# Key norms and router logits as 128x64 products over block-diagonal columns, in newly ordered instruction streams

## The diff under test

There are two parts. The norms and the router logits of a set were 16 products each, with 64 rows contracted; they become 8 products each, with 128 rows contracted against columns that are zero for the other half. The results of both halves then lie side by side in one bank, and the VectorE instructions that read them are adapted. `half_ones` and `w_router` were block-diagonal already. The second part is another order of the calls in the lists of all engines but SyncE; the number of calls stays the same. Among these is `seat_gelu(0)`, which stood last but one in the list of ScalarE and now stands between `move_z(0, 0)` and `move_t(0, 0)`.

```diff
@@ norms
-                    for a, b in CROSS:
-                        last = mm(bank(q, a)[dup[b], c:c + 1], Q[q].kk2[dup[a], chunk_b(c, b)], half_ones[dup[a], a:a + 1], start=True, stop=True)
+                    for b in range(2):
+                        last = mm(bank(q, 0)[dup[b], 2 * c:2 * c + 2], Q[q].kk2[:, chunk_b(c, b)], half_ones, start=True, stop=True)
@@ router
-                    for a, b in CROSS:
-                        last = mm(bank(q, 2 + a)[dup[b], c * EXPERTS:(c + 1) * EXPERTS], Q[q].xnT[dup[a], chunk_b(c, b)],
-                                  w_router[dup[a], EXPERTS * a:EXPERTS * (a + 1)], start=True, stop=True)
+                    for b in range(2):
+                        last = mm(bank(q, 2)[dup[b], 2 * c * EXPERTS:2 * (c + 1) * EXPERTS], Q[q].xnT[:, chunk_b(c, b)], w_router, start=True, stop=True)
@@ key_norms (VectorE)
-                ts(Q[q].st[:, 2, :].rearrange("p (c a) -> p a c", a=2), pair(q, 0, 0, NCH), 1e-24, 4.0, ALU.max, ALU.mult).then_inc(S[q]["kk_max"], 1)
+                ts(Q[q].st[:, 2, :], bank(q, 0)[:, 0:GROUPS], 1e-24, 4.0, ALU.max, ALU.mult).then_inc(S[q]["kk_max"], 1)
@@ top_experts (VectorE)
-                step(q, 1, tt(L.rearrange("p (c a) e -> p a c e", a=2), pair(q, 2, 0, NCH * EXPERTS).rearrange("p a (c e) -> p a c e", c=NCH),
-                              router_b.rearrange("p (a e) -> p a e", a=2).unsqueeze(2).broadcast_to([P, 2, NCH, EXPERTS]), ALU.add))
+                step(q, 1, tt(L, bank(q, 2)[:, 0:GROUPS * EXPERTS].rearrange("p (g e) -> p g e", e=EXPERTS),
+                              router_b[:, 0:EXPERTS].unsqueeze(1).broadcast_to([P, GROUPS, EXPERTS]), ALU.add))
@@ list of TensorE, where the experts of set 0 begin
             router(0)
+            up(0, 0)
             chunk_o(1, 2)
             chunk_r(1, 3)
-            up(0, 0)
+            chunk_sa(1, 3)
+            up(0, 1)
+            chunk_o(1, 3)
             residual_rows(1)
-            chunk_sa(1, 3)
-            chunk_o(1, 3)
-            up(0, 1)
             gates(0)
             up(0, 2)
             down(0, 0)
             head_norm(1)
             down(0, 1)
+            up(0, 3)
             out_proj(1)
-            up(0, 3)
             down(0, 2)
@@ list of TensorE, its first part
             conv(1, 1, range(2, 4))
+            keep_warm(1, 1, FILL)
+            keep_warm(1, 1, FILL)
             turn_x1(0)
-            keep_warm(1, 1, FILL)
             centre_h(1)
@@ list of ScalarE
             move_z(0, 0)
+            seat_gelu(0)
             move_t(0, 0)
...
             gelu(1, 14)
-            seat_gelu(0)
             gelu(1, 15)
```

More of the change, by code:

```diff
@@ L356, in _ @@
             build_bases(0)
+            build_bases(1)
             rsqrt(0, "ln1")
@@ L361, in _ @@
             inverse_norms(1)
-            build_bases(1)
             bonus_keys(1)
@@ L370, in _ @@
             add_gated(0, 3)
-            add_gated(1, 1)
             add_gated(0, 4)
-            add_gated(1, 2)
             add_gated(0, 5)
             add_gated(0, 6)
+            add_gated(1, 1)
+            add_gated(1, 2)
             add_gated(1, 3)
@@ L785, in _ @@
             conv(0, 0, range(0, 2))
+            conv(0, 1, range(0, 2))
             conv(0, 0, range(2, 4))
-            conv(0, 1, range(0, 2))
             conv(0, 1, range(2, 4))
+            conv(1, 0, range(0, 2))
+            conv(1, 0, range(2, 4))
+            late_weights(0)
+            centre_h(0)
             conv(1, 2, range(0, 3))
[L790 to L793, removed]
             conv(1, 2, range(3, 5))
@@ L803, in _ @@
             project_r(0)
-            keep_warm(1, 1, FILL)
+            turn_x1(1)
             norms(0)
-            turn_x1(1)
             project_v(0)
@@ L811, in _ @@
             turn_inverse_norms(0)
+            project_r(1)
+            bonus_rows(0)
+            project_vb(0)
             project_g2(0)
-            project_vb(0)
             norms(1)
-            bonus_rows(0)
-            project_r(1)
             scores(0, 0)
@@ L840, in _ @@
             level_t(0, 2)
+            scores_n(1)
             level_z(0, 3)
-            scores_n(1)
+            x_first(1)
+            level_y(1, 0)
             level_y(0, 4)
             level_t(0, 3)
-            x_first(1)
-            level_y(1, 0)
+            level_z(1, 0)
+            chunk_r(0, 0)
             level_z(0, 4)
-            chunk_r(0, 0)
-            level_z(1, 0)
+            hat(1, 0)
+            level_t(1, 0)
+            level_y(1, 1)
             chunk_sa(0, 0)
-            hat(1, 0)
+            chunk_o(0, 0)
             chunk_state(0, 0)
-            chunk_o(0, 0)
-            level_y(1, 1)
+            level_z(1, 1)
             chunk_r(0, 1)
-            level_t(1, 0)
             chunk_sa(0, 1)
[L858 to L863, removed]
             level_t(1, 1)
             hat(1, 1)
+            chunk_state(0, 1)
+            chunk_o(0, 1)
+            level_y(1, 2)
+            chunk_r(0, 2)
+            chunk_sa(0, 2)
+            level_z(1, 2)
             chunk_state(0, 2)
@@ L869, in _ @@
             chunk_sa(0, 3)
-            level_z(1, 2)
+            level_y(1, 3)
             chunk_o(0, 3)
-            level_y(1, 3)
             level_t(1, 2)
+            residual_rows(0)
             level_z(1, 3)
-            residual_rows(0)
             level_y(1, 4)
@@ L910, in _ @@
             down(0, 3)
+            up(0, 5)
             turn_xn(1)
-            up(0, 5)
+            down(0, 4)
             router(1)
+            up(0, 6)
             up(1, 0)
-            up(0, 6)
+            down(0, 5)
             up(1, 1)
-            down(0, 4)
             up(0, 7)
+            down(0, 6)
+            gates(1)
             up(1, 2)
-            gates(1)
-            down(0, 5)
             down(1, 0)
+            gated_biases(0, 0)
             up(1, 3)
             down(1, 1)
-            down(0, 6)
+            down(0, 7)
             down(1, 2)
-            gated_biases(0, 0)
             up(1, 4)
             down(1, 3)
-            down(0, 7)
+            up(1, 5)
             down(1, 4)
-            up(1, 5)
-            gated_biases(0, 1)
-            gather(0, 0)
             up(1, 6)
@@ L938, in _ @@
             down(1, 6)
+            gated_biases(0, 1)
+            gated_biases(1, 0)
+            gather(0, 0)
             gather(0, 1)
-            gated_biases(1, 0)
             down(1, 7)
@@ L1113, in _ @@
             square(0, "ln1", D ** -0.5)
+            late_weights(0)
             move_sum(1)
-            late_weights(0)
             tokens(1)
@@ L1123, in _ @@
             square_k(0)
-            decay_sum(0)
             projected_k(0)
             move_x1(1)
+            decay_sum(0)
             projected_r(0)
             projected_v(0)
-            rise(0)
             projected_w1(1)
@@ L1133, in _ @@
             projected_g(0, 1)
+            projected_w2(1)
+            rise(0)
+            square_k(1)
+            projected_r(1)
             projected_a(1)
-            square_k(1)
-            projected_w2(1)
+            projected_vb(0)
+            key_factor(1)
+            move_g(0)
+            projected_k(1)
             decay_sum(1)
[L1138 to L1141, removed]
             projected_v(1)
-            projected_k(1)
             projected_g(1, 0)
+            projected_g(1, 1)
             move_first(0)
-            projected_g(1, 1)
-            move_z(0, 0)
             rise(1)
             decay(1)
+            move_z(0, 0)
+            seat_gelu(0)
             move_t(0, 0)
             move_hat(0, 0)
+            move_g(1)
+            move_z(0, 1)
             projected_vb(1)
-            move_z(0, 1)
-            move_g(1)
             move_hat(0, 1)
@@ L1159, in _ @@
             move_z(0, 3)
+            move_first(1)
             move_t(0, 3)
-            move_first(1)
+            move_z(1, 0)
             move_z(0, 4)
             move_r(0, 0)
-            move_z(1, 0)
             move_hat(1, 0)
+            move_t(1, 0)
             move_r(0, 1)
-            move_t(1, 0)
             move_z(1, 1)
-            move_r(0, 2)
             move_t(1, 1)
             move_hat(1, 1)
+            move_r(0, 2)
+            move_z(1, 2)
             move_r(0, 3)
-            move_z(1, 2)
             square(0, "gn", D ** -0.5)
@@ L1177, in _ @@
             move_t(1, 3)
+            move_z(1, 4)
             move_r(1, 0)
-            move_z(1, 4)
             square(0, "ln2", ((1 + LN_EPS) / D) ** 0.5)
@@ L1183, in _ @@
             ffn_affine(0)
+            gelu(0, 0)
             move_r(1, 3)
-            gelu(0, 0)
+            gelu(0, 1)
             gate_tanh(0)
+            gelu(0, 2)
             square(1, "gn", D ** -0.5)
-            gelu(0, 1)
-            gelu(0, 2)
             move_gates(0)
@@ L1193, in _ @@
             gelu(0, 5)
+            gelu(0, 6)
             square(1, "ln2", ((1 + LN_EPS) / D) ** 0.5)
-            gelu(0, 6)
```

(62 more changed lines are left out.)

## The program it belongs to

```python
h = _L0_tok_ref(x, filt, W_k, b_k)              # windows of 8 rows, relu
h = h + attention(_layernorm(h))
h = h + experts(_layernorm(h))

# in attention
kk = k * k_k
kk = kk / jnp.maximum(jnp.linalg.norm(kk, axis=-1, keepdims=True), 1e-12)
k = k * (1.0 + (a - 1.0) * k_a)
def step(S, inp):                                # over the tokens
    r_t, dec_t, k_t, v_t, kk_t, a_t = inp
    b_t = kk_t * a_t
    sa = jnp.einsum('bvk,bk->bv', S, -kk_t)
    S = S * dec_t[:, None, :] + sa[:, :, None] * b_t[:, None, :] + v_t[:, :, None] * k_t[:, None, :]
    return (S, jnp.einsum('bvk,bk->bv', S, r_t))

# in the experts
logits = jnp.einsum('bsd,de->bse', xn, Wr) + br
top_vals, top_idx = jax.lax.top_k(logits, 2)
w = jax.nn.softmax(top_vals, axis=-1)
for e in range(8):
    y_e = gelu(xn @ W1[e] + b1[e]) @ W2[e] + b2[e]
    y = y + y_e * w_full[..., e, None]
```

## The kernel as it stood

| what | value |
|---|---|
| median of 3 runs | 138.02 us |
| the profiled execution | 138.07 us |
| its span, the slowest core | 136.3 us |
| spans of the eight cores | 133.7 to 136.3 us |
| TensorE (PE) busy | 118.4 us, 87% |
| VectorE (DVE) busy | 73.6 us, 54% |
| ScalarE (ACT) busy | 67.0 us, 49% |
| GpSimd (POOL) busy | 39.1 us, 29% |
| share of PE in the chain of waits that ended last | 74% |

### One profiled run, no edit

How to read it: one execution, slowest core, us unless ns; L and a number is a source line. 1 busy time by engine, 2 the same in 40 slices (tenths; PEclk the granted TensorE clock), 3 DMA queues, 4 the chain that set the end, 5 groups by cost and what they waited for, 6 DMA issues and landing times.

```text
span 136.3 us, 6089 instructions; the slowest of 8 cores (133.7 to 136.3 us)
## 1 busy us (share of the span) xinstructions
PE 118.4 (87%) x2774; PEld 81.1 (60%) x2774; DVE 73.6 (54%) x155; ACT 67.0 (49%) x128; POOL 39.1 (29%) x68
## 2 busy tenths in 40 slices
PE   0299998999998999798998788969899999999980
PEld 0267765262475559687886766843656357795660
DVE  0332134979988897752433555574954853461450
ACT  4101355698945784335434350369257766435600
POOL 8103040643480600000000404004078000798330
PEclk9999999999999999999999999999999999999999
DMA  3980000500030000000000000000000000000004
GB/s 105 182 257 18 5 0 0 171 5 0 5 142 19 10 0 5 5 0 5 5 5 5 5 0 5 5 5 0 5 0 5 0 0 7 5 0 5 5 5 154
DMA packets 2090, 3.94 MB, mean 29 GB/s; under 512 B 144, under 2 KB 1168, under 8 KB 2064
## 3 DMA queue, kind: packets, MB, share of 16 engines
q1 hardware_dynamic: 2064, 3.55, 8.7%
HBM read 3.02 MB, written 0.52 MB: 26 GB/s over the span
## 4 chain that ended last, share of the span: by engine, by line
PE 74%; DVE 10%; ACT 6%; DMA 3%; issue 2%; POOL 1%; SPq 0%; DVEq 0%; ACTq 0%
PE psum L748 11%; PE psum L430 10%; PE psum L735 10%; PE psum L387 8%; PE psum L595 4%; DMA late<-in_x 3%; PE psum L611 3%; PE psum L462 3%; PE psum L558 2%; PE psum L439 2%; PE psum L776 2%; PE psum L762 2%; PE psum L671 1%; PE psum L472 1%; PE psum L658 1%
## 5 line engine op out<-in xcount | busy, mean ns | idle before, releaser
L332 POOL TENSOR_TENSOR st<-st,minus_half 128x8 f32<-128x8 f32 x6 | 10.3, 1711 | 53.6 <-DVE st L1245 53.6
L349 POOL TENSOR_TENSOR kT<-kT,early 128x512 f32<-128x512 f32 x12 | 15.1, 1275 | 18.2 <-DVE early L1425 17.9
L1101 ACT ACTIVATE early<-psum,rest 128x512 f32<-128x512 f32 x24 | 15.3, 690 | 3.8 <-PE psum L735 3.8
L735 PE MATMUL psum<-staged_hats,w_up 64*64 64x512 f32 x128 | 16.8, 605 | 0.1
L1425 DVE TENSOR_TENSOR early<-psum,conv_sum_gate 128x512 f32<-128x512 f32 x14 | 9.7, 690 | 10.9 <-PE psum L748 9.6
L748 PEld LDWEIGHTS psum<-rest,early 128*64 128x64 f32 x384 | 12.1, 138 | 5.7 <-issue 4.0
L748 PE MATMUL psum<-rest,early 128*64 128x64 f32 x384 | 13.3, 224 | 0.2 <-DVE kT L1425 0.2
L430 PE MATMUL psum<-late,w_step 128*64 128x248 f32 x32 | 5.6, 498 | 5.8 <-DMA late<-in_x 5.8
L1339 DVE TENSOR_TENSOR gate_rows<-psum,rest 128x512 f32<-128x512 f32 x10 | 6.9, 689 | 4.1 <-PE psum L595 4.1
L1076 ACT COPY aT_XT<-psum 128x512 f32<-128x512 f32 x8 | 4.7, 586 | 6.8 <-PE psum L387 6.8
L430 PEld LDWEIGHTS psum<-late,w_step 128*64 128x64 f32 x32 | 3.2, 179 | 7.1 <-issue 5.8
(11 more groups left out here) (210 smaller groups left out, 271.5 us busy)
## 6 DMA issues: line engine op xcount, KB each, us to landing
front<-in_front SPq DMA_DIRECT2D x1, 577.5 KB, 8.4
rest<-in_rest SPq DMA_DIRECT2D x1, 568.0 KB, 3.8
late<-in_x SPq DMA_DIRECT2D x2, 256.0 KB, 5.4
late<-in_x SPq DMA_DIRECT2D x1, 512.0 KB, 7.6
w_up<-in_up SPq DMA_DIRECT2D x1, 512.0 KB, 3.6
out<-sq_y SPq DMA_DIRECT2D x2, 256.0 KB, 2.9
first<-in_first SPq DMA_DIRECT2D x1, 268.0 KB, 3.3
```

The costliest lines, as they stand in the source:

```text
L332: nc.gpsimd.tensor_tensor(Q[q].st[:, 1, :], Q[q].st[:, 0, :], minus_half[:], ALU.pow).then_inc(S[q]["norm_rstd"], 1)
L349: nc.gpsimd.tensor_tensor(t.acc[:], t.acc[:], t.product[:, e % 2, :], ALU.add).then_inc(S[q]["added"], 1)
L735: last = mm(bank(q, k)[dup[b], :], w_up[dup[a], e, b * HALF:(b + 1) * HALF], Q[q].xnT[dup[a], :], start=True, stop=True)
L1101: activation(Q[q].hid[e % HID_SLOTS][a], bank(q, UP_BANKS[n % len(UP_BANKS)]), ACT.Gelu, bias=b_up[:, e:e + 1]).then_inc(S[q]["act_done"], 1)
```

## Forecast, written ahead of the run

The prediction took TensorE to bound the kernel; -0.7 us from the order around the first Gelu, -0.2 from the products and -0.2 from other moves made about 1.1 us less: 136.9 us, between 135.3 and 138.8 us.

## Measured

New time over old: 1.016, so slower.

The changed kernel takes 140.27 us, the median of 10 runs (139.85 to 140.41); the kernel before took 137.88 us in the same session (10 runs). The ratio is 1.016, with a 95% interval of 1.0136 to 1.0184: slower by 2.4 us by the medians, 2.2 us by the ratio, which is taken over all runs and not from the two medians. The profiled execution has a span of 138.3 us on its slowest core (136.8 to 138.3 us over the cores). One execution of a later kernel ran in a slower state, with a granted clock of 0.83 on two cores, and is left out of its median.

What follows compares the result with a forecast made beforehand.

Steps and rivals of the forecast that it cites:

- TensorE bounds the kernel: Whole kernel: TensorE is busy 118.4 of 136.3 us, so the end moves with its work and its earlier pauses.
- the new products hardly lessen the work: Norms and router on TensorE: each of four groups stays near 0.5 us, 0.1 us saved on each; counted as -0.2 us.
- the table load of Gelu is hidden near 46 us: ScalarE, inverse of set 0: most of the 1.28 us load hides in gaps; first Gelu starts near 89.7, not 91.03 us.
- the pause before `chunk_o(1, 3)` is filled: TensorE, before `chunk_o(1, 3)`: `up(0, 1)`, now placed ahead of it, fills about 1.0 us of a 1.23 us pause.
- this term, forecast at -0.7 us: TensorE, around the first Gelu: 1.0 us filled, up to 0.7 us given back before `head_norm(1)`, 0.35 us filled by `up(0, 3)`.
- the other moves in the levels and chunks: Levels and chunks: the remaining reordered calls together save 0.2 us on balance.
- The other side: Set 0 levels: table load adds 1.28 us, `keep_warm` before `centre_h(1)` 0.2, Gelu gains nothing: 139.2 us; slower by over 0.5%: 0.18.

## Review

### Why the prediction was wrong

The prediction said 136.9 us, in a range of 135.3 to 138.8 us; measured are 140.27 us against 137.88 us, slower by 1.6%, where it forecast about 1.1 us less.

The main cause of the measured outcome is that the new orders put three VectorE instructions beside two-input instructions of GpSimd, which hold them. The scan of set 0 grew from 1.22 to 2.29 us, and two router steps of set 1 from about 0.2 to 1.01 and 1.27 us, on all 8 cores. With the three GpSimd instructions beside them cut to 8 columns and every list left as it is, the changed kernel took 137.7 us for 140.3 us; the same cut took 0.2 us from the kernel before. A fourth instruction, `written_keys(1)` beside `bonus_keys(1)`, grew from 0.68 to 1.33 us and did so with the cut too, so it costs little or nothing. The Trainium skill, GPSIMD Engine Reference, section Specifications, states that VectorE and GpSimd share their SBUF interfaces and contend when VectorE runs in a two-port mode or has two inputs in SBUF. The trace agrees: the scan and the comparison of the router (the step of 1.01 us) have two inputs in SBUF and were held, while VectorE's 128x512 multiplications of a PSUM bank by the gates kept their 0.69 us beside GpSimd's additions. The step of 1.27 us has one input; that it ran in a two-port mode is not shown.

The steps of the prediction, one by one:

- That TensorE bounds the kernel, and that the end moves with its pauses: right. Its two new pauses, 0.81 us before the turned inverse norms and 1.06 us before the gates of set 1, stand behind the held instructions and are gone when GpSimd's work is cut.
- That the new products hardly lessen the work (0.1 us saved on each of four groups allowed): near, with the wrong sign. A router group of 16 records with 128 rows took 0.58 us for the 0.49 us of 32 records with 64 rows; with the new products alone it took 0.57 us, and a group of norms 0.56 us for 0.57 us.
- That the table load of Gelu is hidden near 46 us and the pause before `chunk_o(1, 3)` is filled: right. The load ran at 48.21 us, and the pause fell from 1.23 to 0.29 us; of that, 0.41 us came back before `head_norm(1)`, for which up to 0.7 us were allowed. From the last `chunk_sa` of set 1 to the third `down` of set 0 TensorE needs 9.3 us for 10.2 us, so this term, forecast at -0.7 us, measured -0.9 us.
- "the other moves in the levels and chunks I count as -0.2 on balance": this is the step that failed. It gives no reason for the -0.2 us, and the sum has no term at all for what VectorE and GpSimd do side by side in the front part and in the experts of set 1; the runs showed about 1.8 us lost there. The scan went from before the second set's token steps to behind them, where `bonus_keys(0)` of GpSimd runs; `top_experts(1)` and `top_gates(1)` went between the weighted outputs, each of which releases an addition of GpSimd. Both could have been read from the full diff beside the trace of before, where a pow of GpSimd that overlaps the scan takes 2.49 us, where most others take 1.64 us.
- The other side, given as 139.2 us by the table load on the chain of levels and a `keep_warm`: wrong in its mechanism (and its terms of 1.28 and 0.2 us on 138.0 us make 139.5 us). The load is hidden, and `centre_h(1)` starts only 0.2 us later.

A second loss was not thought of. The new norms take 64 instructions out of TensorE's stream ahead of the first scores, and in the shorter stream it pauses more at fixed instructions without a semaphore that it waits for: 0.13 us a core in the kernel before, 0.88 us in the changed one. With the new products alone, in the old orders, the kernel took 140.1 us, and TensorE's work was 1.1 us longer; with 64 dummy instructions ahead of it, it was as long as before. The length does not account for all of the 2.4 us of that kernel. On one profiled core a pause of 1.29 us was followed by windows with a granted clock of 0.74 and 0.83, though another core paused for 1.35 us and kept its clock, and the time is that of the slowest of eight cores; how much that makes over all runs was not taken apart.

That these pauses are TensorE waiting for its own instructions is the reading that fits, though no run moved such a transfer by itself. All 79 of them in the traces of the nine kernels stand whole multiples of 256 instructions apart, and each ends 1.25 to 1.58 us after a packet of 16 KB of the DMA queue of the kind instruction. Why a packet comes late for one core and not for the next stays open. The profile has the DMA queue of the kind instruction with 22 packets and 0.36 MB before and 21 packets and 0.34 MB after, some 16 KB each. The Trainium skill, Runtime: NRT & Kernel Launch, section Instruction fetch mechanics, states that the streams are refilled in blocks of 16 KiB, 256 instructions, at a cost that is mostly hidden; the packets of 16 KB and the places 256 instructions apart agree, and at most of these places no pause is seen, but the pauses of up to 1.35 us are not hidden.

In all, the changed kernel's TensorE work, from its first product to the end of its last, is 2.4 us longer (128.7 for 126.3 us, medians over the cores). The cut of GpSimd's instructions takes 2.4 us from it, and 0.6 us from the kernel before, so 1.8 us belong to the overlaps of the new orders; the pauses at fixed instructions add 0.88 - 0.13 = 0.75 us; all the other moves together, with the filled pause of the experts among them, give back only about 1.8 + 0.75 - 2.4 = 0.15 us. The 0.9 us gained where the first Gelu no longer waits are lost elsewhere: from the third `down` of set 0 to the last `gather` TensorE needs 33.5 us for 31.6 us, and still 32.1 us with GpSimd's work cut, so some 0.6 us there belong to the new order and products themselves (0.2 us with the products alone). The shares are estimates from these lengths, since the losses hide one another: with the old order restored up to the scores, the scan was short again, the longest pause at the first fixed instruction grew from 0.62 to 1.08 us, and the kernel still took 140.1 us.

### What to carry to other kernels

Before you move an instruction of VectorE, look at what GpSimd runs at its new place: beside a two-input instruction of GpSimd a step of 0.2 us took up to 1.3 us, and in a chain every later step comes late by that much. Removing instructions from a dense stream is itself a change of timing; compare the lengths core by core and look for pauses that no semaphore explains. And when several losses stand in a row, undoing one may show nothing, so take the suspected cause away and leave the order alone.

### What the runs showed of the hardware

- The hold goes both ways, and the one that starts first runs on. Before, the scan started at 28.95 us and kept its 1.22 us, and GpSimd's pow took 2.49 us; after, GpSimd's multiplication started first and took 1.39 us (1.27 us in the other set), and the scan took 2.29 us. So the new orders did not bring the first collision, they changed who is held: GpSimd's four instructions for norms and bonus keys took 8.2 us before and 5.9 us after. Timeline of VectorE, then of GpSimd, in the kernel before:

```profile
28.95 1.22 DVE L1277 TENSOR_TENSOR_SCAN early<-keep,sig_w 128x512 f32<-128x512 f32 x1
```

```profile
29.11 2.49 POOL L336 TENSOR_TENSOR st<-st,minus_half 128x8 f32<-128x8 f32 x1 [2.56 <-DVE st L1270]
```

- A one-input VectorE step is held too: TENSOR_SCALAR on 128x8 took 1.27 us beside a GpSimd addition of 1.28 us, 0.17 us elsewhere.
- 64 waits on a semaphore that was already set, ahead of the wait for the first load, moved TensorE's first product from 5.4 to 8.28 us.
- In the traces of all nine kernels, all 79 pauses of TensorE of over 0.15 us that no semaphore explains, after the first 10 us, stand behind 956 instructions or a multiple of 256 more, and end 1.25 to 1.58 us after a 16 KB packet of the instruction queue.
- On one core a pause of 1.29 us on TensorE was followed by a lower granted clock (0.74 and 0.83 in two windows of 4 us), with a group of 32 records at 1.13 us for 0.69 us. On another core a pause of 1.35 us at the same place was not (1.00 in both windows).
